# Delta rule kernel: where GpSimd's products of gates and AT products stand in a head

**Profiler page.** How to read it: one execution, slowest core, us unless ns; L and a number is a source line. 1 busy time by engine, 2 the same in 40 slices (tenths; PEclk the granted TensorE clock), 3 DMA queues, 4 the chain that set the end, 5 groups by cost and what they waited for, 6 DMA issues and landing times. The chain is left out here.

```text
span 2827.9 us, 57241 instructions
## 1 busy us (share of the span) xinstructions
PE 2476.4 (88%) x21359; PEld 1676.9 (59%) x21550; DVE 2267.7 (80%) x4556; ACT 1895.3 (67%) x4303; POOL 663.6 (23%) x964
## 2 busy tenths in 40 slices
PE   5999999999999999997881799999998999999777
PEld 3777777788777777786441344444444444444444
DVE  5567777776667777774997899999999999999756
ACT  4555555555555555552561599999999999999721
POOL 2534444433334444430563000000000000000000
PEclk8999999999999999999995899999999999999889
DMA  2010101100010111100331499999999999999710
GB/s 53 12 24 21 23 23 24 24 20 22 10 24 21 23 23 24 24 9 27 96 102 27 84 196 204 194 205 201 197 194 190 198 197 200 198 201 200 158 49 11
DMA packets 926283, 263.88 MB, mean 93 GB/s; under 512 B 882484, under 2 KB 920120, under 8 KB 925240
## 3 DMA queue, kind: packets, MB, share of 16 engines
q1 hardware_dynamic: 926008, 260.21, 44.9%
HBM read 43.72 MB, written 15.08 MB: 21 GB/s over the span
## 5 line engine op out<-in xcount | busy, mean ns | idle before, releaser
L1942 DVE TENSOR_REDUCE gmax<-a_ps 128x1 f32<-128x512 f32 (+1 forms) x1664 | 1004.1, 662 | 21.1 <-PE a_ps L1839 11.4
L1917 ACT ACTIVATE prob<-e_ps,bias,sq_all 128x1024 int16<-128x1024 f32 (+1 forms) x896 | 982.2, 1097 | 42.1 <-PE e_ps L1849 41.6
L1849 PE MATMUL e_ps<-K,Q3T 128*128 128x512 bf16 (+1 forms) x1601 | 484.1, 374 | 88.3 <-ACT prob L1917 59.5
L1839 PE MATMUL a_ps<-K,Q3T 128*128 128x512 bf16 (+1 forms) x1536 | 513.9, 376 | 13.7 <-DMA K<-k_parts 12.2
L919 DVE SCALAR_TENSOR_TENSOR conv<-raw,cw,conv 128x1024 f32<-128x1024 f32 x192 | 257.4, 1342 | 60.9 <-ACT conv L745 59.0
L1849 PEld LDWEIGHTS e_ps<-K,Q3T 128*128 128x128 bf16 x1664 | 126.5, 97 | 287.6 <-ACT prob L1917 233.5
L1865 PEld LDWEIGHTS o_ps<-Vq,pT 128*128 128x128 f16 (+1 forms) x6528 | 227.3, 96 | 95.4 <-DMA pT<-prob 19.7
L1839 PEld LDWEIGHTS a_ps<-K,Q3T 128*128 128x128 bf16 x1664 | 151.8, 97 | 156.5 <-DVE gmax L1942 38.9
L1865 PE MATMUL o_ps<-Vq,pT 128*128 128x16 bf16 (+1 forms) x6528 | 232.3, 170 | 11.3 <-DMA pT<-prob 10.6
L437 PE MATMUL pj<-xnT,wk 128*128 128x512 f32 x512 | 237.5, 603 | 1.1 <-PEq L75 0.9
L744 ACT COPY raw<-pj 128x512 f32<-128x512 f32 x128 | 74.9, 585 | 211.7 <-PE pj L437 211.7
(11 more groups left out here) (251 smaller groups left out, 4611.5 us busy)
## 6 DMA issues: line engine op xcount, KB each, us to landing
wk<-in_L_attn_W_qkvz SPq DMA_DIRECT2D x16, 768.0 KB, 4.6
K<-k_parts SPq DMA_DIRECT2D x16, 600.4 KB, 7.0
k_parts<-k3T SPq DMA_DIRECT2D x25, 384.0 KB, 4.1
cx<-in_ctx SPq DMA_DIRECT2D x25, 256.0 KB, 4.1
pT<-prob SPq DMA_TRANSPOSE x384, 3.9
wo<-in_L_attn_W_out SPq DMA_DIRECT2D x16, 256.0 KB, 2.7
lane_n_dram<-NT SPq DMA_DIRECT2D x256, 8.0 KB, 1.5
lane_n<-lane_n_dram SPq DMA_DIRECT2D x16, 128.0 KB, 2.0
```

The lines of the kernel that those rows point to most:

```text
L1839: nc.tensor.matmul(a_ps[(i % UNITS + k) % ARING][:, 0:ga(k).stop - ga(k).start], Q3T[:, which(j, i), t * P:(t + 1) * P], K[hp][:, ga(k)], ...
L1849: last = nc.tensor.matmul(e_ps[(i + k) % 2][:, s - lo:e - lo], Q3T[:, which(j, i), t * P:(t + 1) * P], K[hp][:, s:e], start=True, stop=True)
L1917: nc.scalar.activation(prob[parity(i)][:, ge(k)], e_ps[(i + k) % 2][:, 0:ge(k).stop - ge(k).start], ACT.Exp, bias=bias[parity(i)][:, 0:1], ...
L1942: nc.vector.tensor_reduce(gmax[parity(i)][:, k:k + 1], a_ps[(i % UNITS + k) % ARING][:, 0:ga(k).stop - ga(k).start], AX_X, ALU.max).then_i ...
```

**Old kernel.**

| | before |
|---|---|
| median of 3 runs | 2830.03 us (2829.35 to 2830.57) |
| profiled execution: time / span | 2829.71 us / 2827.9 us |
| mean granted TensorE clock | 0.968 |
| PE busy | 2476.4 us (88%) |
| DVE busy | 2267.7 us (80%) |
| ACT busy | 1895.3 us (67%) |
| POOL (GpSimd) busy | 663.6 us (23%) |

**Reference program.**

```
g = -exp(A_log) * softplus(a + dt_bias)
beta = sigmoid(b)
def step(state, inp):
    qt, kt, vt, gt, bt = inp
    state = state * exp(gt)
    delta = (vt - kt @ state) * bt
    state = state + outer(kt, delta)
    return state, qt @ state
```

**Change tried.** The gates function of GpSimd is split. The copies of gk and bk and the four products gm move ahead of the decays of the body, behind a wait until the segment sums of the head before have been read from gm and the weights are made. The copy of egk stays at the end of the body and gets a semaphore of its own. The last step of the inversion no longer waits for the segment sums. And the AT products of a body get a wait: until out_free has counted all but the last of the additions to x of the head before.

More of the change, by code:

```diff
@@ L296, in phase_delta_rule @@
         gm_ready = sem("gm_ready")
-        cw_ready, gk_ready = sem("cw_ready"), sem("gk_ready")
+        cw_ready, gk_ready, egk_ready = sem("cw_ready"), sem("gk_ready"), sem("egk_ready")
         nt_ready = [sem(f"nt_ready{g}") for g in range(NG)]
@@ L931, in k_numbers @@
                 dve.wait_ge(dve_step, m + 1)
-                dve.wait_ge(gk_ready, 3 * m + 3)
+                dve.wait_ge(gk_ready, 2 * m + 2)
                 for h in range(HV):
@@ L1023, in right_side @@
                 h = g % HV
+                dve.wait_ge(egk_ready, n + 1)
                 dve.wait_ge(g_full[g], n * G_STEPS[1] + KS_STEP)
@@ L1151, in taps, with end_gates, gates @@
                 nc.gpsimd.tensor_copy(cw[par][:, 2:4, :], cw_all[:, bass.ds(m * HV + 2 * NK, HV), :]).then_inc(cw_ready, 1)
-            def gates(m, par):
-                for src, dst in ((G_all, gk), (B_all, bk), (EG_all, egk[par])):
+            def end_gates(m, par):
+                nc.gpsimd.tensor_copy(egk[par][:].rearrange("p h c b -> p (h c b)"),
+                                      EG_all[:, bass.ds(m * NG * B, NG * B)]).then_inc(egk_ready, 1)
+            def gates(m):
+                for src, dst in ((G_all, gk), (B_all, bk)):
                     nc.gpsimd.tensor_copy(dst[:].rearrange("p h c b -> p (h c b)"),
                                           src[:, bass.ds(m * NG * B, NG * B)]).then_inc(gk_ready, 1)
-                pool.wait_ge(gk_ready, 3 * m + 1)
+                pool.wait_ge(gk_ready, 2 * m + 1)
                 for g in range(NG):
@@ L1211, in invert @@
                     if j == SUB - 2:
-                        after_segments(m)
                         if not isinstance(m, int) or m > 0:
@@ L1227, in _ @@
             taps(0, 0)
-            gates(0, 0)
+            gates(0)
+            end_gates(0, 0)
             taps(1, 1)
@@ L1231, in _ @@
                 clear(c)
+            after_segments(0)
+            gates(1)
+            end_gates(1, 1)
             invert(0)
-            gates(1, 1)
             def body(n, j, par, stage, stage2):
+                reach(pool, out_free, 2 * (n * NG - 1))
                 for g in range(NG):
@@ L1239, in body @@
                     taps(n + 2, par)
+                    after_segments(n + 1)
+                    gates(n + 2)
                 for g in range(HV):
@@ L1246, in body @@
                 if stage2:
-                    gates(n + 2, par)
+                    end_gates(n + 2, par)
             each_head(body)
```

**Forecast.** The prediction took a TensorE-VectorE chain, slowed by GpSimd, to bound each head's end, and TensorE the rest. Removing 2.65 us at 15 boundaries gives 40 us, less 3 to 4 given back: 37 us less, 2792 us, range 2779 to 2811.

**Outcome.** The edit saved 1.8% of the run time.

| | before | after |
|---|---|---|
| median | 2830.3 us (2829.35 to 2837.51, 4 runs) | 2783.55 us (2776.19 to 2785.71, 4 runs) |
| profiled execution, span | 2827.9 us | 2782.1 us |
| DVE busy | 2267.7 us | 2256.0 us |
| POOL (GpSimd) busy | 663.6 us | 675.9 us |

The ratio of after to before is 0.9824, 95% interval 0.9808 to 0.984: 46.8 us less.

The account below looks back on a forecast made before the run.

Parts of the forecast that it names:

- the waits of TensorE of 0.79 and 1.86 us: End of a head: TensorE's waits for the gated AT and a PSUM bank freed by an addition to x both go away.
- their sum, 2.65 us: Gain at each of 15 head boundaries from removing both TensorE waits, 40 us in all.
- a small further gain: Beyond the 37 us, shorter gaps might save a little more; no size was given.
- before GpSimd starts: End of a head: two gate multiplications on VectorE take 1.33 us without GpSimd beside them, 2.65 us with it.
- TensorE has hardly a gap in the rest of the head: From the end-of-head waits to the middle of the next head, TensorE has hardly a gap and bounds the rest.
- the AT products would stretch the convolution steps: Next key's convolution steps: 2 to 3 us delay a head against 2.90 us idle, costing 0 to 0.5 us.
- the start would lose 2 to 4 us: Kernel start: head 1's products precede the first inversion and run beside head 0's triangles, costing 2 to 4 us once.
- The sum: Whole kernel: 40 us won less 3 to 4 us given back, 37 us less.
- The way to the other side: Convolution steps and masked copies each wait out a 1.27 us product: 3.3 us lost a head, about 2880 us; slower: chance 0.08.

**Why the prediction was right, and where its sum was short.**

The main cause. At the end of each head TensorE waited for VectorE, and VectorE was being held up by GpSimd: two gate multiplications of the output (each reads two 128x512 tiles from SBUF) took 2.65 us beside GpSimd's products of gates, and 1.28 us once these were gone; two 128x4 operations that read two small tiles each took 1.06 and 1.21 us beside the AT products (GpSimd's masking of the matrices AT, eight products a head) and 0.15 and 0.13 us without. Together VectorE got 3.36 us back in that stretch, and the stretch became 3.36 us shorter. The change removes no work; it moves GpSimd's work to stretches in which VectorE has idle time behind it. A body (the work of one head in the loop) went from 79.35 to 76.19 us and the kernel from 2830.3 to 2783.55 us (ratio 0.9824, interval 0.9808 to 0.984).

What shows it. With the products of gates early but the AT products free to follow at once, the kernel took 2822.8 us: the AT products took the vacant place. With the wait alone added to the kernel before it took 2797.51 us. The two halves alone gain about 7 us (5 by the ratio of 0.9983) and 32 us against the runs of the kernel before beside them, both together 47 us, more than the sum: moved early, the products of gates only make room for the AT products, unless these are held back. With four products that nobody reads put back into that place, the kernel took 2795.67 us, 12 us above the kernel after, so the loss needs no instruction that depends on the products; with memsets of about the same total length instead (5.20 against 5.05 us), which keep GpSimd busy but read nothing, it took 2780.66 us.

The Trainium skill, page "SBUF — State Buffer", section "Who interferes with whom", says that VectorE and GpSimd share a pair of SBUF ports as an exclusive lock, and that "a DVE instruction with two SBUF inputs contends with a GpSimd instruction that reads SBUF", not with one that only writes it. The traces agree on whom it hits: 2.65 against 1.28 us beside products, 1.28 us beside memsets. They also fit a lock that is held for a whole instruction: the 128x4 operation of 1.06 us started inside an AT product and ended with it (712.42 and 712.40 us). The ports themselves no trace shows.

Point by point:

- That the waits of TensorE of 0.79 and 1.86 us (for the gated tile, and for the bank that an addition to x must free) would both go: right. No gap is left there in the trace after.
- That their sum, 2.65 us, is the gain of a head: the term that was too small. The stretch from the first output projection of a head to the third took 714.91 - 705.71 = 9.20 us before and 693.21 - 687.37 = 5.84 us after, 3.36 us less. The prediction named a small further gain as possible, but did not price it. VectorE's own rows do: 1.37 us less for the gate multiplications, 0.91 and 1.08 us less for the two 128x4 operations, 3.36 us in all. TensorE's rows understate it: they list 0.79 + 1.86 us, 0.22 us more in a third wait that was left out, and nothing for the other 0.49 us. Where matmuls follow each other without a gap, their recorded times overlap, and a stall takes away that overlap as well, about 0.16 us for each of the three.
- The same reckoning fits the other kernels. With the wait alone added only the 128x4 operations were relieved, 1.99 us, and the body became 79.35 - 77.36 = 1.99 us shorter. With four spare products put back, the gate multiplications took 0.97 us longer, and the body 77.17 - 76.19 = 0.98 us. With the wait alone taken out, the gate multiplications and the 128x4 operations took 2.85, 0.41 and 1.10 us, 2.80 us more in all, and the body 79.01 - 76.19 = 2.82 us more. (The bodies compared are ones whose other waits of TensorE are alike to some 0.03 us.)
- That the gate multiplications take 1.33 us "before GpSimd starts": a misreading. GpSimd was at work on the small blocks of the inversion at that time (products of 0.76 and 0.59 us at 700.66 and 701.50 us). The time without GpSimd's company is 1.28 us.
- That TensorE has hardly a gap in the rest of the head: right, but those gaps did not all stay as they were. Its two waits for VectorE just ahead of the stretch grew from 0.67 and 0.24 us to 0.80 and 0.31 us, so of the 3.36 us a body keeps 3.16 us. GpSimd works on the small blocks at that time, and VectorE operations with both operands in SBUF take longer there (0.84 against 0.69 us); that this is the same contention is likely, but no run shows it.
- That the AT products would stretch the convolution steps by 2 to 3 us, just within the 2.90 us of idle time, for 0 to 0.5 us a head: the mechanism and size were right, 2.16 us of stretch with 0.73 us left, and the cost was zero. The predicted sum took off 3 to 4 us for this and the start together, where the middles of its two ranges make 6.8 us; as this cost nothing, that did no harm. In the same way the products of gates cost the triangular matrices on VectorE 0.49 us, of 2.01 us of idle time.
- That the start would lose 2 to 4 us, as the products for head 1 come before the first inversion: not settled. The first decay (GpSimd's products with last_e, once in each body) came 4.6 us later (133.08 against 128.47 us), but 3.66 us of that were there at GpSimd's first copy of weights (37.72 against 34.06 us), ahead of all changed code. From that copy to the first decay it was 94.41 us before and 95.36 us with the wait alone, both with the old start; with the new start it was 95.36 us after, and 95.00, 93.20 and 97.18 us in the other three kernels. The executions differ by more than the effect that was looked for.
- The sum: 37 us were predicted, from 15 x 2.65 less 3 to 4 us. From the first to the last decay the trace has 1173.49 us before and 1125.31 us after, 48.2 us less, or 3.2 us a head; the later first decay takes 4.6 us from that, and the part behind the last decay is 2.2 us shorter, which gives the 45.8 us between the profiled executions. The likeliest value of 2792 us was therefore 8 us too high, within the range.
- The way to the other side, that every convolution step and masked copy (VectorE's four operations behind the convolution steps, from PSUM, with a mask) would wait out a product and the head lose 3.3 us: it did not come about. VectorE was held up 2.16 us, not 8.9, as a masked copy, which reads one operand from PSUM, was not held up beside an AT product (0.42 us before, 0.43 us after), and the three convolution steps together lost less than the 3.8 us that three products take. GpSimd is held up in its turn (AT products of 2.13 to 2.26 us in place of 1.27).

The lengths from the first to the last decay put all kernels side by side:

| kernel | median us | first to last decay, us | one body, us |
|---|---|---|---|
| before | 2830.3 | 1173.49 | 79.35 |
| after | 2783.55 | 1125.31 | 76.19 |
| products of gates early, no wait | 2822.8 | 1165.61 | 79.01 |
| wait alone, on before | 2797.51 | 1142.14 | 77.36 |
| after + four spare products | 2795.67 | 1136.97 | 77.17 |
| after + nine spare memsets | 2780.66 | 1122.56 | 75.98 |

The body is one of the middle of the loop. Bodies of one kernel differ by up to 0.5 us (79.33 to 79.80 us before). Why a body with the memsets is 0.21 us shorter than without them can be read from TensorE's two waits for VectorE ahead of the stretch: 0.67 and 0.23 us with the memsets, 0.80 and 0.31 us without. Two bodies of the memset kernel have waits of 0.82 and 0.32 us instead, and these take 76.21 and 76.22 us. The intervals of the two kernels' times overlap.

**What to carry to other kernels.**

An engine that is 23% busy, and that neither TensorE nor VectorE waits for in the stretch, can still cost time through the operations that it slows down: look for an operation of VectorE whose duration differs between two places of the same trace, and at what GpSimd does beside it. Where TensorE waits for VectorE, take the price from how much longer VectorE's operations are, not from TensorE's listed waits: 3.36 against 2.65 us here. Put GpSimd's reading work beside VectorE operations that take an operand from PSUM, or where VectorE has idle time behind it, and count that idle time first; a semaphore wait that holds GpSimd back can be worth more than starting early. Moving one piece of such work out is of little use if the next piece moves in.

**What the runs showed of the hardware.**

- GpSimd's products hold VectorE up, its memsets do not. Nine memsets of 128x512, 5.20 us, left two gate multiplications at 1.28 us; products of 128x512 in the same place made them 2.25 us.
- On VectorE's side, operations with one operand in PSUM were not held up: four additions to x took 1.65 us beside the AT products and 1.65 us without. Operations with both in SBUF were held up, large and small: two of 128x512 took 2.65 us in place of 1.28 us, and one of 128x4, 0.13 us by itself, took 1.21 us, nearly a whole product of 1.27 us.
- It works both ways: beside the convolution steps an AT product took up to 2.26 us in place of 1.27 us, and a copy of 128x8 took 1.22 us in place of 0.19 us.
- In the profile a stall of TensorE costs some 0.16 us more than the idle time that is listed for it (3.36 us gained for 2.87 us of listed idle time in three stalls).
